# A recurrent attention and expert kernel: second routing, score additions and the last projections moved

## The chip, the cores and the metric

The kernel runs on one core of a Trainium2 chip. The metric is the device time of one execution in microseconds (us), lower is better. The engines are TensorE (PE in the rows), VectorE (DVE), ScalarE (ACT), GpSimd (POOL) and SyncE (SP), which issues most of the transfers; PEld is TensorE loading weights.

## The reference

The input x has 32 x 256 tokens of 128 features, 64 tiles of 128 tokens. In short:

```python
xn = layernorm(x)
qkvw = xn @ w_qkvw                      # q, k, v, w: features split in 4 x 4 parts
attn = softmax((q @ k.T) * 2 ** -0.5)   # 16 x 16 per group, 2 channels per head
s = (attn @ v) * w @ w_out
expert = argmax(xn @ centroids.T)       # one of 8 experts for each token
alpha = sigmoid(sum(xn * centroids[expert]))
h = layernorm(xn) * gamma[expert] + beta[expert]
y = xn + relu(h @ W1[expert].T + b1[expert]) @ W2[expert].T + b2[expert]
out = x + s * silu(alpha * y + (1 - alpha) * xn)
```

The attention is a softmax over 16 keys for each of 16 queries, for very many small groups, with two channels to a head: it is elementwise work on wide tiles more than matrix products. The experts' layer is computed for the chosen expert only, so tokens are sorted by expert ("routing") and scattered into tiles in DRAM.

## The kernel before, in words

**Opening (to about 62 us).** The 64 token tiles are normalised in 8 groups. The normalised rows go to z_dram; a second normalisation goes into XH. Router scores are computed group by group. Routing is done on VectorE in two halves of 32 tiles: route_max (maximum, one-hot), route_ahead, then route_first or route_second (prefix sums to slots), which end in a semaphore route_ready. GpSimd scatters each tile's rows to their slots in xs_dram by indirect transfers, `scatter(t)`, t from 0 to 63. TensorE transposes the weights of the experts (transpose_w, eight for W1, then eight for W2), ScalarE copies them back (evac_w, L718). In between TensorE multiplies W1 by beta for a bias (L1057), ScalarE scales W1 by gamma (L781), and VectorE adds the bias (L1394); each of the last two increments w1_ready.

**Rounds.** The attention runs in 32 rounds n = 0 to 31 (NS = 32), in four groups of eight. The 128x2048 tile of scores of round n is made by product_a (into EXY, L1290) and product_b (into the single buffer Bb, L1298), which must be added. For the first three rounds (DVE_ADDS = 3) VectorE adds them itself (add_on_vector, L1307). For the others GpSimd issues an accumulating transfer of Bb onto EXY (add_score, L569), and product_b(n), which overwrites Bb, waits until the transfer of n - 1 has landed. Then halve (four steps, L1324) finds a maximum, subtract (L1332) takes it off and increments s_ready, ScalarE takes the exponential (exp, L742), exp_v (two operations, L1344) multiplies by the values and increments ev_ready, TensorE sums over keys (sum_parts, L999, 128 records), ScalarE copies the sums (evac_parts, L792), TensorE finishes (sum_quads, L1011), and VectorE divides and weighs (invert L1352, weigh L1358, result L1369, which increments f_ready).

In iteration n VectorE's loop does product_a(n + 3), product_b(n + 3), halve(n + 2) mixed with invert, weigh and result of n - 1, subtract(n + 2), and exp_v(n + 1).

**Experts.** FFN lists how many of 72 expert tiles each round takes on TensorE and ScalarE (ffn_tile: L1016, L1024, L1031, L1034 and L748, L755, L762). The results are added to z_dram by GpSimd's add_y (L556). Rounds 27 and 28 have three tiles each, rounds 29 to 31 none.

**GpSimd's list.** It is one list in order: 27 scatters (SCATTER_FIRST = 64 - 37), then for each round an add_score(n + 3), up to two add_y, the round's SCATTERS (7, 7, 5, 3, ...), and the remaining add_y. A wait at its head holds back all that is queued behind it.

**End.** The attention's results are projected with w_out in 16 units of two rounds. Units 0 to 11 go in groups of four; the last four are "alone": `one_oT` transposes a unit (L870, 128 records), ScalarE copies it, `project_alone` (L980) multiplies it into all four banks of part_ps, and ScalarE copies that. part_ps is also where sum_parts writes, so sum_parts of the next round waits for the copy, and project_alone waits for evac_parts. Units 12, 13 and 14 are done in rounds 27, 29 and 31, unit 15 behind the last round. order(n) gives where in a round the late work, the parts (sums) and the quads stand: the middle part of a round is a loop m = 0 to 3, with an expert tile at each m as long as there are any. The gates, silu of z (gate, L730, a table load of ScalarE when it follows an exponential), and the products of gate and projection (product, L1414, and L1420, which adds x for units 10 to 15) are spread over the last rounds by GATES and PRODUCTS. ring_uses lists the order in which two PSUM banks are used; TensorE and ScalarE follow it.

## Time and profile before

| | us |
|---|---|
| median of 3 runs | 583.72 |
| lowest, highest | 581.18, 585.0 |
| the profiled execution, its own time | 583.17 |
| its span, first to last instruction | 581.3 |
| VectorE busy | 554.1 |
| TensorE busy | 475.7 |
| ScalarE busy | 362.6 |
| GpSimd busy | 313.8 |

The profiled execution's time holds the span and 1.9 us around it. Busy times of several engines overlap. Times in the rows are from the start of the span.

### The profile page before, as it was taken

What the parts mean: (1) busy time and instruction counts of PE and PEld (TensorE: products, weight loads), DVE (VectorE), ACT (ScalarE), POOL (GpSimd) and SP (SyncE); (2) the same over time, 40 slices, a digit from 0 to 9 for tenths busy, and PEclk for the clock granted to TensorE, in tenths of its full rate; (3) what the DMA queues carried; (4) which work ended last, traced back from release to release, by engine and by line L of the source; (5) the groups of instructions that cost most, each with busy time, mean ns of one, the idle gap of its engine ahead of it and who ended that gap; (6) DMA issues with size and microseconds to landing.
All of it is one profiled execution on the core that took longest, in us unless ns stands there. A gap on an engine that the chain in (4) does not pass through costs nothing.

```text
span 581.3 us, 18906 instructions
## 1 busy us (share of the span) xinstructions
PE 475.7 (82%) x7575; PEld 362.5 (62%) x7575; DVE 554.1 (95%) x703; ACT 362.6 (62%) x860; POOL 313.8 (54%) x249
## 2 busy tenths in 40 slices
PE   1666767259899999989899989898988898989855
PEld 1445665226677767767677767676766676776534
DVE  6997999999999999999999999999999999999776
ACT  3787443434866666767766667586666575656562
POOL 4578888788788888624244252222442522545152
PEclk9898756787999999999999999999999999989786
DMA  9999925656779878676688686666776866668799
GB/s 245 293 371 323 330 99 182 151 127 144 163 153 223 181 161 172 155 147 131 136 195 181 130 176 127 122 126 123 149 154 121 173 139 129 134 134 186 212 198 209
DMA packets 88821, 101.79 MB, mean 175 GB/s; under 512 B 6624, under 2 KB 71712, under 8 KB 84896
## 3 DMA queue, kind: packets, MB, share of 16 engines
q0 software_dynamic: 22832, 46.82, 43.3%
q1 hardware_dynamic: 65808, 53.73, 33.0%
q8 instruction: 62, 1.02, 0.7%
q14 instruction: 23, 0.19, 0.1%
q10 hardware_dynamic: 96, 0.03, 0.0%
HBM read 45.87 MB, written 28.47 MB: 128 GB/s over the span
## 4 chain that ended last, share of the span: by engine, by line
DVE 47%; PE 21%; issue 15%; ACT 7%; DMA 5%; POOL 2%; SPq 1%; ACTq 0%; DVEq 0%
DVE EXY L1344 13%; DVE Bb L1298 8%; DVE EXY L1290 7%; PE part_ps L999 7%; DVE WW L1324 7%; PE bank L1024 3%; PE bank L1034 3%; DVE WW L1352 2%; DMA WW<-w_dram 2%; PE bank L870 2%; PE bank L875 1%; DMA z_dram<-EXY 1%; DVE EXY L1307 1%; DVE EXY L1149 1%; PE bank L1011 1%
## 5 line engine op out<-in xcount | busy, mean ns | idle before, releaser
L556 POOL DMA_INDIRECT z_dram<-XH x72 | 131.0, 1819 | 47.6 <-ACT XH L762 29.6
L999 PE MATMUL part_ps<-EXY,ident 32*32 32x384 f32 x4096 | 127.1, 523 | 26.5 <-DVE EXY L1344 22.3
L1344 DVE TENSOR_TENSOR EXY<-EXY,VW 128x2048 f32<-128x2048 f32 x64 | 143.6, 2284 | 2.5 <-ACT EXY L742 2.5
L550 POOL DMA_INDIRECT xs_dram<-XH,slot x64 | 109.8, 1715 | 19.5 <-issue 19.5
L999 PEld LDWEIGHTS part_ps<-EXY,ident 32*32 32x32 f32 x4096 | 70.2, 106 | 73.6 <-issue 28.8
L569 POOL DMA_DIRECT2D EXY<-Bb x29 | 27.6, 950 | 150.2 <-DVE Bb L1298 150.2
L755 ACT ACTIVATE WW<-bank,WW 128x128 f32<-128x128 f32 x288 | 82.1, 370 | 36.1 <-PE bank L1024 36.1
L1024 PE MATMUL bank<-WW 128*128 128x128 f32 x576 | 79.0, 280 | 11.1 <-ACT WW L755 7.5
L792 ACT ACTIVATE parts<-part_ps 128x1536 f32<-128x1536 f32 x32 | 46.3, 1448 | 61.9 <-PE part_ps L999 61.9
L1034 PE MATMUL bank<-WW 128*128 x576 | 82.5, 287 | 0.6 <-ACT WW L755 0.6
L1024 PEld LDWEIGHTS bank<-WW 128*128 128x128 f32 x576 | 71.7, 195 | 14.9 <-issue 10.6
L1298 DVE TENSOR_TENSOR Bb<-QK 128x2048 f32<-128x2048 f32 x32 | 73.1, 2284 | 3.3 <-DMA z_dram<-EXY 3.3
L1290 DVE TENSOR_TENSOR EXY<-QK 128x2048 f32<-128x2048 f32 x32 | 73.1, 2284 | 0.0
L1034 PEld LDWEIGHTS bank<-WW 128*128 128x128 f32 x576 | 70.6, 193 | 2.8 <-issue 0.8
L875 PEld LDWEIGHTS bank<-wq,xnT 128*128 128x128 f32 x512 | 61.8, 197 | 16.4 <-issue 11.7
L875 PE MATMUL bank<-wq,xnT 128*128 128x128 f32 x512 | 68.5, 287 | 2.0 <-ACT QK L649 0.9
L1332 DVE TENSOR_TENSOR EXY<-EXY,WW 128x2048 f32<-128x2048 f32 x30 | 68.8, 2292 | 1.0
L742 ACT ACTIVATE EXY<-EXY 128x2048 f32<-128x2048 f32 x32 | 61.2, 1913 | 12.1 <-DVE EXY L1332 12.1
L1324 DVE TENSOR_TENSOR WW<-WW 128x512 f32<-128x512 f32 (+2 forms) x90 | 40.0, 445 | 0.1
L762 ACT ACTIVATE XH<-bank,XH 128x128 f32<-128x128 f32 x72 | 27.2, 378 | 19.2 <-PE bank L1034 14.5
L1352 DVE RECIPROCAL WW<-bank 128x128 f32<-128x128 f32 x32 | 30.4, 951 | 7.4 <-PE bank L1011 7.4
L1324 DVE TENSOR_TENSOR WW<-EXY 128x1024 f32<-128x1024 f32 x30 | 36.6, 1220 | 0.0
(178 smaller groups left out, 624.9 us busy)
## 6 DMA issues: line engine op xcount, KB each, us to landing
EXY<-Bb POOLq DMA_DIRECT2D x29, 1024.0 KB, 8.2
WW<-w_dram SPq DMA_DIRECT2D x72, 258.0 KB
xs_dram<-Bb POOLq DMA_DIRECT2D x6, 780.0 KB, 9.7
XH<-xs_dram SPq DMA_DIRECT2D x72, 65.0 KB, 2.7
z_dram<-EXY SPq DMA_DIRECT2D x8, 512.0 KB, 6.6
out<-in_L_attn_x SPq DMA_DIRECT2D x8, 512.0 KB, 11.8
EXY<-in_L_attn_x SPq DMA_DIRECT2D x7, 512.0 KB, 5.3
x_bg<-in_L_attn_x SPq DMA_DIRECT2D x6, 512.0 KB
```

What stands on the lines that cost most here:

```text
L550: pool.indirect_dma_start(out=xs_dram, out_offset=bass.IndirectOffsetOnAxis(ap=slot[:, t:t + 1], axis=0), in_=xhat[:, home(t), :], in_offs ...
L556: pool.indirect_dma_start(out=z_dram, in_=ysb[:, k % NYS, :], in_offset=None, out_offset=bass.IndirectOffsetOnAxis(ap=xs[:, k % NXS, D + 1 ...
L755: act.activation(hT[:, k % 2, c, :], hT_ps[:, c * P:(c + 1) * P], ACT.Relu, bias=w1slot[:, k % NW1, F + c:F + c + 1]).then_inc(h_ready, 1)
L875: ins = pe.matmul(dst[:, h * NR * C:(h + 1) * NR * C], tok[:, hh * j + h, :], wq[:, i * NR * C:(i + 1) * NR * C], start=True, stop=True)
L999: ins = pe.matmul(part_ps[cols, i, 0:3 * N], ident[rows, rows], triple(n)[rows, :, key * N:(key + 1) * N], start=(g == 0), stop=(g == H // ...
L1024: ins = pe.matmul(hT_ps[:, c * P:(c + 1) * P], w1slot[:, k % NW1, c * P:(c + 1) * P], xsT[:, k % 2, :], start=True, stop=True)
L1034: ins = pe.matmul(y_ps, hT[:, k % 2, c, :], W2s[:, bass.ds(e * F + c * P, D)], start=False, stop=(c == FC - 1))
L1290: return dve.tensor_tensor(view(triple(n)[:, e_at(n), :]), queries(QK[:, m, 0, 0, p0:p0 + HP, :]), keys(QK[:, m, 0, 1, p0:p0 + HP, :]), AL ...
L1298: dve.tensor_tensor(view(Bb[:, :]), queries(QK[:, m, 1, 0, p0:p0 + HP, :]), keys(QK[:, m, 1, 1, p0:p0 + HP, :]), ALU.mult).then_inc(prod_r ...
L1324: own.inc(dve.tensor_tensor(top[:, 0:half], src[:, 0:half], src[:, half:2 * half], ALU.max))
L1332: dve.tensor_tensor(s.rearrange("p (g n) -> p g n", g=H), s.rearrange("p (g n) -> p g n", g=H), top[:, 0:N].unsqueeze(1).broadcast_to([P, ...
L1344: ins = dve.tensor_tensor(view(triple(n)[:, ev_at(n) + d, :]), view(triple(n)[:, e_at(n), :]), keys(VW[:, m, d, 0, p0:p0 + HP, :]), ALU.mult)
```

## The change

- VectorE: route_max(1) moves ahead of the wait for z_dram's stores. Only score 0 is added by VectorE. The order becomes product_b(0), the addition, halve and subtract 0, product_a(1), product_b(1), route_ahead(1), exp_v(0), route_second, the bias, product_a(2), product_b(2), halve and subtract 1. In round 0 exp_v(1) stands between product_a(3) and product_b(3).
- GpSimd: add_score(1) is issued ahead of scatter 9, add_score(2) ahead of scatter 17.
- ScalarE: exp(1) comes behind the copies of the second eight weights. TensorE waits for w1_ready before round 0.
- The lone units 12, 13, 14 are done in rounds 27, 28 and 30 (`ALONE_AT`): one_oT behind the round's first expert tile, sum_quads at m = 1, the projection at m = 2. Round 30 has ten gates and round 31 nine products, one more each.

```diff
-DVE_ADDS = 3
+DVE_ADDS = 1
+EARLY_ADDS = {9: 1, 17: 2}
...
+ALONE_AT = {NS - 5: FIRST_ALONE, NS - 4: FIRST_ALONE + 1, NS - 2: FIRST_ALONE + 2}
...
-GATES = {NS - 3: 3, NS - 2: 9, NS - 1: 2}
-PRODUCTS = {NS - 2: 2, NS - 1: 8}
+GATES = {NS - 3: 3, NS - 2: 10, NS - 1: 2}
+PRODUCTS = {NS - 2: 2, NS - 1: 9}
...
 def unit_alone(n):
-    return (n - 3) // 2 if n % 2 and (n - 3) // 2 >= FIRST_ALONE else None
+    return ALONE_AT.get(n)
...
+def alone_step(unit):
+    return min([n for n in ALONE_AT if ALONE_AT[n] == unit] + [NS - 1])
...
 def order(n):
-    if n == NS - 1:
+    if unit_alone(n) is not None:
         return 2, -1, 1
-    if late_uses(n) or unit_alone(n) is not None:
+    if late_uses(n):
         return 1, -1, 2
     return 0, -1, 1
...
             for t in range(SCATTER_FIRST):
+                if t in EARLY_ADDS:
+                    add_score(EARLY_ADDS[t])
                 scatter(t)
             later = iter(range(SCATTER_FIRST, NT))
             done = 0
             for n in range(NS):
-                if n < NS - DVE_ADDS:
-                    add_score(n + DVE_ADDS)
+                if n + 3 < NS:
+                    add_score(n + 3)
...
-            exp(1)
             for u in range(E, 2 * E):
                 evac_w(u)
+            exp(1)
...
                         if m < len(ffn):
                             ffn_tile(ffn[m])
+                        if m == 0 and alone is not None:
+                            evac("one_oT", alone, 0, next_bank("one_oT", alone, 0))
...
                 pe.wait_ge(proj_ready, unit)
-                pe.wait_ge(part_ready, min(2 * unit + 4, NS))
+                pe.wait_ge(part_ready, alone_step(unit) + 1)
...
-                if n % 2 == 0 and unit_alone(n - 1) is not None:
+                if unit_alone(n - 1) is not None:
                     pe.wait_ge(proj_ready, unit_alone(n - 1) + 1)
...
             pe.wait_ge(route_ready, 2)
+            pe.wait_ge(w1_ready, 2)
...
+            route_max(1)
             dve.wait_ge(xhat_pool, NG)
             for n in range(NXN):
                 dve.wait_ge(xn_out[n], 16 * ((NG + NXN - 1 - n) // NXN))
-            for n in range(2):
-                if n:
-                    product_a(n, n)
-                else:
-                    dve.wait_ge(zeroed, 16 * (FT // FILL))
-                product_b(n, n)
-                add_on_vector(n)
-                if n == 0:
-                    route_max(1)
-                else:
-                    route_ahead(1)
...
+            dve.wait_ge(zeroed, 16 * (FT // FILL))
+            product_b(0, 0)
+            add_on_vector(0)
+            halve_and_subtract(0)
+            product_a(1, 1)
+            product_b(1, 1)
+            route_ahead(1)
+            exp_v(0, 0)
+            exp_v(0, 1)
             route_second()
...
-            exp_v(0, 0)
-            exp_v(0, 1)
             product_a(2, 2)
             product_b(2, 2)
-            add_on_vector(2)
-
+            halve_and_subtract(1)
...
                 if n + 3 < NS:
                     product_a(n + 3, (n + 3) % NQ)
+                    if n == 0:
+                        exp_v(1, 0)
+                        exp_v(1, 1)
                     product_b(n + 3, (n + 3) % NQ)
...
-                if n + 1 < NS:
+                if 0 < n < NS - 1:
                     exp_v(n + 1, 0)
                     exp_v(n + 1, 1)
```

TensorE's list has the same move as ScalarE's (one_oT at m = 0), and ring_uses too. halve_and_subtract(n) is the four halving steps and the subtraction of before, as a function.

## Rows read from the trace of the kernel before

**Rows 1.** The page's part 1: busy time, share of the span, instructions of each engine.
```profile
PE 475.7 (82%) x7575; PEld 362.5 (62%) x7575; DVE 554.1 (95%) x703; ACT 362.6 (62%) x860; POOL 313.8 (54%) x249
```

**Rows 2.** The view of waits: VectorE's, between 95 and 530 us.
```profile
DVE WW L1352 <- PE bank L1011: 0.9, 1, 0.9
DVE EXY L1344 <- ACT EXY L742: 0.2, 1, 0.2
```

**Rows 3.** VectorE's timeline from 58 us on: start, time, instruction, [idle before].
```profile
58.89 2.29 DVE L1298 TENSOR_TENSOR Bb<-QK 128x2048 f32<-128x2048 f32 x1 [3.27 <-DMA z_dram<-EXY]
...
63.54 0.42 DVE L1166 TENSOR_REDUCE OO<-OO 128x32 f32<-128x256 f32 x1
...
65.71 1.22 DVE L1324 TENSOR_TENSOR VW<-EXY 128x1024 f32<-128x1024 f32 x1
...
75.20 2.29 DVE L1307 TENSOR_TENSOR EXY<-EXY,Bb 128x2048 f32<-128x2048 f32 x1
...
82.84 0.16 DVE L1240 TENSOR_SCALAR OO<-OO 128x8 f32<-128x8 f32 x1
...
98.04 2.29 DVE L1298 TENSOR_TENSOR Bb<-QK 128x2048 f32<-128x2048 f32 x1
...
104.90 2.28 DVE L1298 TENSOR_TENSOR Bb<-QK 128x2048 f32<-128x2048 f32 x1
107.10 1.22 DVE L1324 TENSOR_TENSOR WW<-EXY 128x1024 f32<-128x1024 f32 x1
...
109.86 2.29 DVE L1332 TENSOR_TENSOR EXY<-EXY,WW 128x2048 f32<-128x2048 f32 x1
...
118.68 2.29 DVE L1298 TENSOR_TENSOR Bb<-QK 128x2048 f32<-128x2048 f32 x1
```

**Rows 4.** GpSimd's timeline: a scatter beside wide work, one beside narrow, a score addition.
```profile
71.91 1.90 POOL L550 DMA_INDIRECT xs_dram<-XH,slot  x1 [0.30 <-issue]
...
85.32 0.95 POOL L550 DMA_INDIRECT xs_dram<-XH,slot  x1 [0.30 <-issue]
...
107.49 0.97 POOL L569 DMA_DIRECT2D EXY<-Bb  x1 [1.68 <-DVE Bb L1298]
```

**Rows 5.** Line L569 (the score additions) between 100 and 180 us.
```profile
DMA to landing us min/median/max: 7.1/7.9/8.5
```

**Rows 6.** The same line over the whole span.
```profile
DMA to landing us min/median/max: 7.1/8.2/10.2
```

**Rows 7.** TensorE's timeline: the bias products.
```profile
66.61 13.65 PE L1057 MATMUL part_ps<-OO,WW 128*128 128x1 f32 x64
```

**Rows 8.** ScalarE's timeline: the last copies of the weights' second half.
```profile
92.39 1.23 ACT L718 ACTIVATE WW<-bank 128x512 f32<-128x512 f32 x2 [0.35 <-PE bank L948]
```

**Rows 9.** TensorE's timeline in rounds 28 to 31.
```profile
533.83 0.85 PE L1011 MATMUL bank<-parts,quad 128*32 128x384 f32 x8
...
543.85 2.09 PE L980 MATMUL part_ps<-XH,OO 32*128 32x128 f32 x32 [0.71 <-ACT OO L649]
545.87 1.51 PE L1011 MATMUL bank<-parts,quad 128*32 128x384 f32 x8
547.30 4.84 PE L999 MATMUL part_ps<-EXY,ident 32*32 32x384 f32 x128
...
557.38 4.79 PE L999 MATMUL part_ps<-EXY,ident 32*32 32x384 f32 x120 [2.34 <-DVE EXY L1344]
...
566.81 1.30 PE L1011 MATMUL bank<-parts,quad 128*32 128x384 f32 x8
```

**Rows 10.** ScalarE's timeline in round 30.
```profile
549.60 1.28 ACT L742 ACT_TABLE_LOAD   x1
...
556.51 2.17 ACT L730 ACTIVATE WW<-WW 128x512 f32<-128x512 f32 x4
```

**Rows 11.** VectorE's timeline in round 30 and at the end.
```profile
547.44 0.96 DVE L1352 RECIPROCAL WW<-bank 128x128 f32<-128x128 f32 x1 [2.23 <-PE bank L1011]
...
577.70 0.69 DVE L1420 TENSOR_TENSOR xnT<-xnT,Bb 128x512 f32<-128x512 f32 x1
```

More of the change, by code:

```diff
@@ L147, in ring_uses @@
         uses += step_uses(n)
-        uses += [("one_oT", unit_alone(n), 0)] if unit_alone(n) is not None else []
         for m in range(MOST):
@@ L152, in ring_uses @@
                 uses += [("y", at + m, 0)]
+            if m == 0 and unit_alone(n) is not None:
+                uses += [("one_oT", unit_alone(n), 0)]
             if m == late:
@@ L807, in _ @@
                     alone = unit_alone(n)
-                    if alone is not None:
-                        evac("one_oT", alone, 0, next_bank("one_oT", alone, 0))
                     ffn = ffn_tiles(bg, q)
@@ L1078, in _ @@
                     alone = unit_alone(n)
-                    if alone is not None:
-                        fill("one_oT", alone, 0, next_bank("one_oT", alone, 0))
                     late, sums, quads = order(n)
@@ L1085, in _ @@
                             ffn_tile(ffn[m])
+                        if m == 0 and alone is not None:
+                            fill("one_oT", alone, 0, next_bank("one_oT", alone, 0))
                         if m == late:
@@ L1370, in result, with halve_and_subtract @@
                                   VW[:, q // 2, :, 1, HP * (q % 2):HP * (q % 2) + HP, :], ALU.mult).then_inc(f_ready, 1)
-            dve.wait_ge(xhat_pool, NG)
-            for n in range(NXN):
-                dve.wait_ge(xn_out[n], 16 * ((NG + NXN - 1 - n) // NXN))
-            for n in range(2):
-                if n:
-                    product_a(n, n)
-                else:
-                    dve.wait_ge(zeroed, 16 * (FT // FILL))
-                product_b(n, n)
-                add_on_vector(n)
-                if n == 0:
-                    route_max(1)
-                else:
-                    route_ahead(1)
+            def halve_and_subtract(n):
                 halved = None
@@ L1389, in _ @@
                 subtract(n, halved)
+            route_max(1)
+            dve.wait_ge(xhat_pool, NG)
+            for n in range(NXN):
+                dve.wait_ge(xn_out[n], 16 * ((NG + NXN - 1 - n) // NXN))
+            dve.wait_ge(zeroed, 16 * (FT // FILL))
[7 more added lines that the diff above has]
+            exp_v(0, 1)
             route_second()
@@ L1394, in _ @@
             dve.tensor_tensor(w1v[:, :, F:], out_ps[:, 0:E * FC].rearrange("p (e c) -> p e c", e=E),
-                      b1T.rearrange("p (e c) -> p e c", e=E), ALU.add).then_inc(w1_ready, 1)
-            exp_v(0, 0)
-            exp_v(0, 1)
+                              b1T.rearrange("p (e c) -> p e c", e=E), ALU.add).then_inc(w1_ready, 1)
             product_a(2, 2)
             product_b(2, 2)
-            add_on_vector(2)
+            halve_and_subtract(1)
             def product(u):
```

## The prediction

> **What bounds the kernel now.** I read the page's busy shares first. VectorE is busy for 554.1 of 581.3 us and TensorE for 475.7 [rows 1]; the reader is to see that one engine's work nearly fills the span. Next I read VectorE's waits between 95 and 530 us: 0.9 and 0.2 us in all [rows 2]. So in that stretch every microsecond by which VectorE starts round 1 earlier or later comes out again at round 28, unless another engine falls behind. The change can gain only ahead of that stretch, where work is taken from VectorE, and behind it, where VectorE waits for others again. Then I read the timelines around both ends: VectorE's and GpSimd's from 58 to 125 us, and those of TensorE, ScalarE and VectorE from 540 us on.
>
> The sum is made against the profiled execution, 583.17 us (span 581.3), which lies 0.55 below the median of the runs, 583.72.
>
> **Front: what VectorE loses in work.** It idles 3.27 us ahead of product_b(0) at 58.89 for the stores of z_dram, so it is free at 55.62 [rows 3]. route_max(1) stands from 63.54 to 65.71, 2.17 us; moved into that wait it ends at 57.8 and is hidden, if ScalarE's last score copy is there by 55.6. Two additions leave VectorE. One is a wide operation of 2.29 us [rows 3] and a step of some 2.3 us, so 4.6 us. Together VectorE's work ahead of round 1 falls by 6.8 us.
>
> The rest moves without a price as far as I can bound it. TensorE's bias products, 13.65 us from 66.61 [rows 7], start behind route_max(1)'s result at 65.8; now they start when the first eight weight transposes are over, near 63.5, and end near 77.2. exp_v(0) now lies ahead of the second routing and ends near 77.8, so route_second finds its prefix sums there; up to 0.5 us if not. ScalarE's exp(1) moves behind the last eight weight copies. These end at 93.6 [rows 8] and now about 3 us earlier, while its scores are only ready at 95.7 (below). exp(1) then takes about 1.9 us and exp_v(1) asks for it at 97.9, behind product_a(3): 0 to 0.5 us, I take 0. TensorE's new wait for w1_ready holds back sum_parts(0) until about 87, behind it all of TensorE's queue; before, sum_parts(0) waited for exp_v(0) until 95.9, so the wait costs nothing.
>
> **Front: what the two transfers do to GpSimd's queue.** This is the step that decides. GpSimd runs one list in order. Before, it issues 27 scatters and then add_score(3), at 107.49 [rows 4]. Now add_score(1) stands ahead of scatter 9 and add_score(2) ahead of scatter 17, and each waits for VectorE's product_b of the same number. Queued behind add_score(2) are scatters 17 to 26, ten of them, and then add_score(3), for which VectorE's product_b(4) waits: it overwrites Bb, which that transfer reads.
>
> When is product_b(2) there? Before, it starts at 98.04 [rows 3]. Ahead of it vanish route_max (2.17), the addition of score 1 (2.33 with its step) and halve and subtract of score 1, which now come later: 2.76 us from 107.10 to 109.86 [rows 3] and 2.20 for the subtraction, 4.96. So it starts at 98.04 - 9.46 = 88.6 and ends at 90.9. GpSimd has reached that place some 4 us before: scatter 16 goes out at 85.32 [rows 4], and the addition placed at scatter 9 costs about as much as the narrower work beside the scatters gives back. It waits, issues at 90.9 + 0.3 = 91.2, and is free for scatter 17 at 92.5 (0.97 and 0.30 between).
>
> How long do ten scatters take? A scatter takes 0.95 us beside narrow operations of VectorE, and 1.90 beside a 128x2048 operation with two SBUF inputs; with the 0.30 between two, one goes out each 2.20 us [rows 4], which is also VectorE's pace with such operations. In the whole timeline a scatter that starts inside a wide operation ends 0.83 to 0.88 us after it, and one that starts outside takes about 0.95. VectorE's list from 88.6 is product_b(2), halve(1) from 90.8, subtract(1) 93.5, product_a(3) 95.7, exp_v(1) 97.9 and 100.1, product_b(3) 102.4, halve(2) 104.6, subtract(2) 107.3, product_a(4) 109.5 to 111.8. By that rule the scatters start at 92.5, 93.8, 97.0, 99.2, 101.4, 103.6, 105.8, 107.1, 108.4 and 110.7, and the last ends at 112.6. add_score(3) goes out at 112.9. If scatter 24 falls just inside the subtraction, it is 114.2.
>
> The additions between 100 and 180 us land 7.1 to 8.5 us after issue, median 7.9 [rows 5]. So product_b(4), which VectorE could start at 111.7, starts at 112.9 + 7.9 = 120.8: a new wait of 9.1 us. Before, it starts at 118.68 [rows 3]. The gain of 6.8 less 9.1 is a loss of about 2.2 us (bounds: 112.9 + 7.1 = 120.0, a loss of 1.3; 114.2 + 10.2, the slowest landing of the whole span [rows 6], = 124.4, a loss of 5.7). I take the median, since GpSimd's neighbours are the same. Behind that wait GpSimd has caught up, since its scatters are short while VectorE idles; product_b(5) finds its transfer landed some 4 us ahead, and the rounds go on at their pace.
>
> On this contention the Trainium skill (SBUF — State Buffer, "Who interferes with whom") says two things: that a VectorE instruction with two SBUF inputs contends with a GpSimd instruction that reads SBUF, which the 1.90 beside the 0.95 of [rows 4] bears out; and, marked as inferred, that a tensor_tensor does not hold up the writing of DMA descriptors. By the second alone scatters would not stretch here; the measured 1.90 us goes against it for scatters, which read their offsets. If it held, the case below called "the queue keeps up" would be the result.
>
> **Tail.** All times here are in the frame of before; the 2.2 us are added at the end. Before, one_oT(13) and project_alone(13) stand in round 29 between sum_parts(29) and sum_quads(29): the projection runs from 543.85, sum_quads at 545.87 [rows 9], and VectorE waits 2.23 us [rows 11]. Now round 29 has neither. But round 28 gets one_oT(13) ahead of sum_quads(28) and its projection ahead of sum_parts(29), and round 30 gets one_oT(14) and project_alone(14).
> Round 28: behind sum_parts(28), TensorE has a tile (2.3), one_oT(13) (2.6 to 4.6), a tile (2.3) and then sum_quads(28), at about 536 to 537 where it was at 533.83 [rows 9]. VectorE reaches invert(28) near 535 and waits 1 to 2 us. From invert(28) to the end of exp_v(30) it needs 9.4 us, so exp_v(30) ends at about 545.9; it was at 545.2 (547.44 less the wait of 2.23) [rows 11].
> Round 30: sum_parts(30) 4.84, one_oT(14) about 4.6 (what lies between sum_parts(31), 557.38 and 4.79, and 566.81 in [rows 9]), sum_quads(30) 1.3 to 1.5, the projection 2.09 [rows 9], and 0.6 for ScalarE's copy ahead of sum_parts(31): 13.4 us, so sum_parts(31) starts at 559.3, where it was at 557.38 after a wait for VectorE [rows 9]. It ends at 564.1. ScalarE now has ten gates between that copy and evac_parts(31): a table load of 1.28 and ten times 0.54 (2.17 for four) [rows 10], 6.7 us, so until about 566.0. Its copy of the parts (1.45) ends at 567.4 and sum_quads(31) starts there, 0.6 later than its 566.81 [rows 9].
> From there on something goes away: before, one_oT(14) stood between sum_parts(31) and sum_quads(31), and VectorE had six products of about 1.4 us left behind result(31), until 578.4 [rows 11]. Now it has five, and TensorE's path sets the end: sum_quads 1.3, VectorE's three steps 1.8, one_oT(15) 3.0, copy 0.6, projection 2.1, last product and sum 1.4, to 577.6. That is 0.8 earlier; I take 0.5 of it, since the accumulating stores of the first ten units end close behind. Bounds: 2 us gained if round 28 makes no wait, 3 us lost if one_oT and tiles take their longer forms.
>
> **Sum.** 583.17 + 2.2 - 0.5 = 584.9, and 0.55 more against the median: 585.4 us. One per cent, 5.8 us, is about what a measurement of this kernel can tell from no change.
>
> **Rivals.**
> *The queue keeps up.* Were the scatters not stretched, ten would take 12.5 us, and add_score(3) would go out when product_b(3) is ready, at 104.6 + 0.3; it lands at 112.8 and VectorE waits 1.1 us instead of 9.1. For it: the shortest scatter row is 0.95, and while VectorE idles they are short. Against it: the 1.90 rows come at every wide operation. Then 583.72 - 6.8 + 1.1 - 0.5 = 577.5 us.
> *The lone units hold up the end* (the slower side). With one_oT(13) at 4.6 and tiles at 2.9, sum_quads(28) comes near 540 instead of 536.5, exp_v(30) ends 4 us later than I say, and round 30's chain hangs on it. It decides from the point where sum_quads(28) comes after 537. Price: 4 us more at sum_parts(31), with round 30's own items in their long forms another 1.5. For it: TensorE has no cover in rounds 27 to 30 and its clock may fall. Against it: the same items are moved, not added, and sum_parts(29) is 0.5 us late at most in my walk. Then 585.4 + 5.0 = 590.4 us.
> *Routing is not hidden*, because the last scores come late. VectorE starts product_b(0) up to 2.2 us later, and the queue's list is shifted with it: 587.6 us.
> *A half of the queue's delay*: one or two of the ten scatters fall beside narrow work, 2.2 us each: 581 to 583 us.
>
> **Chances.** Forecast 0.55 (own range 583 to 588.5); half of the delay 0.11 (581 to 583); queue keeps up 0.17 (577.5, just below the bound); lone units 0.12; routing not hidden 0.05. Faster by over 1% (below 577.9): 0.17. Slower by over 1% (above 589.6): 0.13. Within: 0.70. The range takes in the rival on the fast side and most of the one on the slow side: 577 to 590.
>
> **What would show it.** Right: a wait of 8 to 11 us of VectorE at product_b(4) for the transfer into EXY, with add_score(3) issued at 112 to 115 us; add_score(2) issued near 91 after GpSimd idled 4 to 5 us; no wait at product_b(3) and less than 0.5 at exp_v(1); route_max(1) at 55.6; sum_parts(31) gated by the projection of unit 14, and evac_parts(31) by the gates. Wrong: scatters of 0.95 beside wide operations, or add_score(3) out before 108; a wait of VectorE between rounds 2 and 27; sum_quads(28) later than 538.

## The result and the profile after

The changed kernel takes 586.12 us, median of 20 runs (584.17 to 589.53); the kernel before 582.38 in its 20 runs (580.13 to 586.49). The ratio is 1.0053, 95% interval [1.0037, 1.0068]: half a per cent slower, inside the one per cent that was called no change, but clear of 1. The ratio is worth 3.1 us, the two medians stand 3.7 apart; the experiments below go by ratios. The forecast was 585.4 us. The profiled execution took 587.22 us, span 585.3; before 583.17 and 581.3.

VectorE's timeline in the changed kernel, to be held against [rows 3] (product_b is L1310 here, exp_v L1356, route_max L1178):

```profile
57.66 0.41 DVE L1178 TENSOR_REDUCE OO<-OO 128x32 f32<-128x256 f32 x1
...
60.46 2.29 DVE L1310 TENSOR_TENSOR Bb<-QK 128x2048 f32<-128x2048 f32 x1 [0.55 <-DMA z_dram<-EXY]
...
99.49 4.49 DVE L1356 TENSOR_TENSOR EXY<-EXY,VW 128x2048 f32<-128x2048 f32 x2
103.89 2.28 DVE L1310 TENSOR_TENSOR Bb<-QK 128x2048 f32<-128x2048 f32 x1
...
121.41 2.29 DVE L1310 TENSOR_TENSOR Bb<-QK 128x2048 f32<-128x2048 f32 x1 [8.06 <-DMA EXY<-Bb]
```

route_max of the second half has taken the place of the wait for z_dram (3.27 us before, 0.55 now). There is no wait at exp_v(1) or product_b(3), and one of 8.06 us at product_b(4), where VectorE had none. product_b(0) starts at 60.46, 1.57 later than before. In the other kernels it came between 58.5 and 60.6, before's own order included (60.61 in e2_tail_only), so I count that as variation between runs and measure from there: product_b(4) comes 60.95 us behind product_b(0), before 59.79. That is +1.16.

GpSimd's timeline over the same stretch; L559 is a scatter, L578 a score addition:

```profile
92.70 0.95 POOL L578 DMA_DIRECT2D EXY<-Bb  x1 [1.68 <-DVE Bb L1310]
93.96 1.19 POOL L559 DMA_INDIRECT xs_dram<-XH,slot  x1 [0.30 <-issue]
95.45 2.75 POOL L559 DMA_INDIRECT xs_dram<-XH,slot  x1 [0.30 <-issue]
...
107.31 0.96 POOL L559 DMA_INDIRECT xs_dram<-XH,slot  x1 [0.31 <-issue]
...
112.28 1.90 POOL L559 DMA_INDIRECT xs_dram<-XH,slot  x1 [0.30 <-issue]
114.18 0.99 POOL L578 DMA_DIRECT2D EXY<-Bb  x1
...
116.78 0.96 POOL L559 DMA_INDIRECT xs_dram<-XH,slot  x1 [0.30 <-issue]
```

Ten scatters stand between add_score(2) at 92.70 and add_score(3) at 114.18. Beside VectorE's wide operations they take 1.90 to 2.75 us, beside narrow ones 0.96 to 1.19 (0.96 at 107.31), and 0.96 again while VectorE waits (116.78). From 114.18 to the start of product_b(4) is 7.2 us.

VectorE's view of waits from 50 to 582 us:

```profile
DVE Bb L1310 <- DMA EXY<-Bb: 8.1, 1, 8.1
DVE WW L1364 <- PE bank L1022: 3.5, 2, 2.6
DVE EXY L1356 <- ACT EXY L753: 3.0, 1, 3.0
DVE XH L1424 <- ACT WW L741: 2.5, 2, 2.1
```

The second, third and fourth rows (TensorE's sum_quads, ScalarE's exp and its gates) all lie in the last 35 us. The row of L741, the gates, is the one to note. The end of the kernel in TensorE's timeline (L1010 sum_parts, L1022 sum_quads, L881 one_oT), against [rows 9]:

```profile
530.01 2.02 PE L881 MATMUL bank<-perm_q,OO 32*32 32x32 f32 x128
...
534.59 0.85 PE L1022 MATMUL bank<-parts,quad 128*32 128x384 f32 x8
...
546.78 5.71 PE L1010 MATMUL part_ps<-EXY,ident 32*32 32x384 f32 x115 [2.19 <-DVE EXY L1356]
...
558.05 0.27 PE L881 MATMUL bank<-perm_q,OO 32*32 32x32 f32 x2 [3.51 <-issue]
...
562.59 5.04 PE L1010 MATMUL part_ps<-EXY,ident 32*32 32x384 f32 x128 [0.81 <-ACT OO L660]
570.45 0.85 PE L1022 MATMUL bank<-parts,quad 128*32 128x384 f32 x8 [2.83 <-ACT parts L803]
```

ScalarE's timeline there (L741 gates, L803 evac_parts):

```profile
562.46 1.28 ACT L741 ACT_TABLE_LOAD   x1
...
566.89 2.17 ACT L741 ACTIVATE x_bg<-x_bg 128x512 f32<-128x512 f32 x4
568.98 1.42 ACT L803 ACTIVATE parts<-part_ps 128x1536 f32<-128x1536 f32 x1
```

So sum_parts(31) hangs on the projection of unit 14 and sum_quads(31) on the gates, as forecast. What was not forecast is at the stores. VectorE's wait for the gates and its last row, GpSimd's accumulating stores, and SyncE's stores with its wait for VectorE, one fence each. A row with x2 or x7 runs from the first instruction's start to the last one's end, and for an engine that only issues it takes in the waits between:

```profile
564.42 0.69 DVE L1424 TENSOR_TENSOR XH<-XH,WW 128x512 f32<-128x512 f32 x1 [2.11 <-ACT WW L741]
...
579.20 0.69 DVE L1430 TENSOR_TENSOR xnT<-xnT,Bb 128x512 f32<-128x512 f32 x1
```

```profile
562.60 1.28 POOL L572 DMA_DIRECT2D out<-XH  x1 [10.19 <-DVE XH L1424]
565.40 9.13 POOL L572 DMA_DIRECT2D out<-XH  x7 [1.53 <-DVE XH L1424]
```

```profile
570.56 4.42 SPq L489 DMA_DIRECT2D out<-XH  x2
...
579.92 1.12 SPq L489 DMA_DIRECT2D out<-xnT  x1
```

```profile
SPq L489 <- DVE XH L1430: 3.6, 1, 3.6
```

The view of line L489, SyncE's six stores, from issue to landing:

```profile
DMA to landing us min/median/max: 4.7/5.7/6.6
```

The same stores in the kernel before, GpSimd first, then SyncE, then the view of SyncE's line L480:

```profile
560.01 10.44 POOL L563 DMA_DIRECT2D out<-XH  x8 [6.79 <-DVE XH L1414]
```

```profile
571.44 1.73 SPq L480 DMA_DIRECT2D out<-XH  x2
...
578.42 0.37 SPq L480 DMA_DIRECT2D out<-xnT  x1
```

```profile
DMA to landing us min/median/max: 2.5/3.7/5.0
```

Products wait for gates, the gates for ScalarE's copy of the projection, so seven of the eight accumulating stores go out from 565.40 instead of in one row from 560.01 to 570.45. Counted from round 28's product_b, the last of the eight is issued at 46.7 and lands at 58.1 (before, 44.4 and 55.6), while VectorE's last operation ends at 56.4 (57.5): it lands 1.7 us behind that end, where it landed 1.9 ahead of it.

The row of 4.42 us is no slow issue: each of SyncE's first two stores is issued in 0.38 us in both kernels, and the row holds 3.6 us in which the second one waits for its product, which now comes behind result(31). What is slower is the landing. The last store, which the end waits for, takes 1.12 us to issue instead of 0.37 and lands 4.7 us after its start instead of 2.5 (the lowest figure of each view). VectorE's last operation ends 5.41 us ahead of the span's end, before 2.91. Counted from round 28's product_b, VectorE ends 1.1 us earlier than before (56.40 against 57.48), and the span 1.4 later (61.81 against 60.39).

The 4.0 us between the two spans are thus 1.57 of variation ahead of product_b(0), 1.16 of front, -0.15 in the rounds between and 1.42 of tail.

### The profile page after: what moved, and what is told of

The parts are those of the page before. It is cut to its first block, busy times and chain, and to the rows that moved or that the text cites. A ratio compares the mean times of both kernels' runs of the same rounds, so it can differ in the third digit from the quotient of the medians.

```text
span 585.3 us, 18904 instructions
## 1 busy us (share of the span) xinstructions
PE 474.6 (81%) x7575; PEld 361.1 (62%) x7575; DVE 549.6 (94%) x701; ACT 363.6 (62%) x860; POOL 314.7 (54%) x251
## 3 DMA queue, kind: packets, MB, share of 16 engines
q8 instruction: 62, 1.02, 0.7%
## 4 chain that ended last, share of the span: by engine, by line
DVE 45%; PE 21%; issue 15%; DMA 7%; ACT 6%; POOL 5%; SPq 1%; DVEq 0%; ACTq 0%
DVE EXY L1356 13%; DVE Bb L1310 8%; DVE EXY L1302 7%; PE part_ps L1010 7%; DVE WW L1336 6%; POOL xs_dram L559 4%; PE bank L1045 3%; DVE WW L1364 3%; PE bank L1035 3%; DMA WW<-w_dram 2%; DMA z_dram<-EXY 1%; PE bank L886 1%; DMA EXY<-Bb 1%; PE bank L1022 1%; PE bank L881 1%
## 5 line engine op out<-in xcount | busy, mean ns | idle before, releaser
L565 POOL DMA_INDIRECT z_dram<-XH x72 | 133.1, 1848 | 37.7 <-ACT XH L773 19.1
L1356 DVE TENSOR_TENSOR EXY<-EXY,VW 128x2048 f32<-128x2048 f32 x64 | 143.5, 2284 | 3.1 <-ACT EXY L753 3.0
L1010 PE MATMUL part_ps<-EXY,ident 32*32 32x384 f32 x4096 | 124.3, 516 | 14.7 <-DVE EXY L1356 7.2
L559 POOL DMA_INDIRECT xs_dram<-XH,slot x64 | 106.7, 1668 | 19.5 <-issue 19.5
L578 POOL DMA_DIRECT2D EXY<-Bb x31 | 29.5, 952 | 158.5 <-DVE Bb L1310 158.5
L1010 PEld LDWEIGHTS part_ps<-EXY,ident 32*32 32x32 f32 x4096 | 69.2, 105 | 58.8 <-issue 25.0
L1310 DVE TENSOR_TENSOR Bb<-QK 128x2048 f32<-128x2048 f32 x32 | 73.1, 2285 | 8.6 <-DMA EXY<-Bb 8.1
L886 PEld LDWEIGHTS bank<-wq,xnT 128*128 128x128 f32 x512 | 64.4, 204 | 22.5 <-issue 11.8
L886 PE MATMUL bank<-wq,xnT 128*128 128x128 f32 x512 | 71.3, 295 | 8.0 <-ACT QK L660 6.6
L803 ACT ACTIVATE parts<-part_ps 128x1536 f32<-128x1536 f32 x32 | 46.3, 1446 | 41.9 <-PE part_ps L1010 41.8
L1022 PE MATMUL bank<-parts,quad 128*32 128x384 f32 x256 | 28.8, 521 | 22.1 <-DVE OO L1381 17.8
```

Of the source, the lines that this page charges most:

```text
L559: pool.indirect_dma_start(out=xs_dram, out_offset=bass.IndirectOffsetOnAxis(ap=slot[:, t:t + 1], axis=0), in_=xhat[:, home(t), :], in_offs ...
L565: pool.indirect_dma_start(out=z_dram, in_=ysb[:, k % NYS, :], in_offset=None, out_offset=bass.IndirectOffsetOnAxis(ap=xs[:, k % NXS, D + 1 ...
L886: ins = pe.matmul(dst[:, h * NR * C:(h + 1) * NR * C], tok[:, hh * j + h, :], wq[:, i * NR * C:(i + 1) * NR * C], start=True, stop=True)
L1010: ins = pe.matmul(part_ps[cols, i, 0:3 * N], ident[rows, rows], triple(n)[rows, :, key * N:(key + 1) * N], start=(g == 0), stop=(g == H // ...
L1310: dve.tensor_tensor(view(Bb[:, :]), queries(QK[:, m, 1, 0, p0:p0 + HP, :]), keys(QK[:, m, 1, 1, p0:p0 + HP, :]), ALU.mult).then_inc(prod_r ...
L1356: ins = dve.tensor_tensor(view(triple(n)[:, ev_at(n) + d, :]), view(triple(n)[:, e_at(n), :]), keys(VW[:, m, d, 0, p0:p0 + HP, :]), ALU.mult)
```

## The experiments

The front is the moved routing with the two transfers, the tail the placement of the lone units with gates and products. All kernels compute the whole reference. "Profile" below means one profiled execution of the kernel named. In this table the wait is that of VectorE at product_b(4); the next four columns are us from the start of round 28's product_b to the start of sum_quads(28), to VectorE's last end, to the landing of GpSimd's last accumulating store (in the table: last add lands) and to the span's end.

| kernel | ratio, 95% | wait | sum_quads(28) | VectorE ends | last add lands | span ends |
|---|---|---|---|---|---|---|
| before | 1 | none | 12.9 | 57.5 | 55.6 | 60.4 |
| changed | 1.0053 [1.0037, 1.0068] | 8.06 | 11.1 | 56.4 | 58.1 | 61.8 |
| e1 front only | 1.0008 [0.9981, 1.0034] | 8.06 | 9.8 | 56.6 | 55.8 | 60.0 |
| e2 tail only | 1.0041 [1.0019, 1.0062] | none | 16.6 | 57.0 | 60.0 | 63.8 |
| e3 | 1.0007 [0.9982, 1.0032] | 3.52 | 11.1 | 54.5 | 56.4 | 60.1 |
| e4 | 1.0014 [0.9993, 1.0035] | 2.02 | 11.0 | 54.0 | 56.1 | 59.8 |
| e5 | 0.9994 [0.9974, 1.0014] | 1.15 | 9.9 | 55.7 | 53.9 | 58.6 |
| e6 | 1.0064 [1.0042, 1.0085] | 11.86 | 9.8 | 54.4 | 52.6 | 57.9 |
| e7 | 1.0036 [1.0013, 1.0058] | 8.08 | 16.6 | 58.5 | 58.7 | 62.5 |
| e8 | 1.0027 [0.9993, 1.0061] | 2.73 | 13.2 | 57.0 | 57.5 | 61.6 |
| e9 | 1.0034 [1.0013, 1.0055] | 8.13 | 11.1 | 55.6 | 53.8 | 58.4 |
| e10 | 1.0073 [1.0048, 1.0098] | 1.97 | 17.0 | 60.2 | 58.9 | 63.0 |
| e11 | 1.0059 [1.0033, 1.0085] | 8.1 | 16.3 | 60.2 | 59.5 | 64.2 |
| e12 | 1.0022 [1.0003, 1.0041] | 8.1 | 9.9 | 55.9 | 53.8 | 58.6 |

The gap between VectorE's last end and the span's follows the landing. In the eight profiles in which GpSimd's last accumulating store lands ahead of VectorE's end, the gap is 2.7 to 4.0 us; in the six in which it lands behind, 4.0 to 6.7, and the widest, in e2, goes with the latest landing, 3.0 us behind. e8 is among the six though its tail is that of the kernel before, so the placement is not the only thing that can bring it about.

**e1, the front alone, and e2, the tail alone.** Each is the kernel before with one half of the diff.

```diff
 e1: front
-DVE_ADDS = 3
+DVE_ADDS = 1
+EARLY_ADDS = {9: 1, 17: 2}
 e2: tail
+ALONE_AT = {NS - 5: FIRST_ALONE, NS - 4: FIRST_ALONE + 1, NS - 2: FIRST_ALONE + 2}
-GATES = {NS - 3: 3, NS - 2: 9, NS - 1: 2}
+GATES = {NS - 3: 3, NS - 2: 10, NS - 1: 2}
```

> The changed front (routing hidden, scores 1 and 2 by transfer) with the end of before. Queue theory: VectorE does 6.8 us less and waits about 8 us at product_b(4) for add_score(3), issued 21.5 us after add_score(2) because ten scatters stand between them; net +1.3 us, ratio to before 1.002 (1.000 to 1.004). Rival, the end is harmless and the whole measured loss of 3.1 us lies in the front: ratio 1.005. Rival, the queue wait is made good by the idle time it gives to others: ratio 0.99.

> The end of the changed kernel (lone units 12, 13, 14 in rounds 27, 28, 30; ten gates, nine products) with the front of before. By my prediction's tail: -0.5 us, ratio 0.999. By the profile of the changed kernel, whose last VectorE instruction comes 1.1 us earlier against the rounds but whose last store lands 2.5 us later behind it, since the first ten units' accumulating stores go out 4 us later: +1 to +2 us, ratio 1.002 to 1.003. If the whole loss is in the end: 1.005.

Measured: 1.0008 [0.9981, 1.0034] and 1.0041 [1.0019, 1.0062]. The halves add to the whole (1.0049 against 1.0053). Most of the loss is in the tail: 2.4 us by e2, 2.6 by changed less e1, and not the gain of 0.5 that I predicted. The front costs some 0.5 us, and no loss at all lies within e1's interval, though the wait that was expected is there.

The profiles say the same if they are averaged, which one needs to do, as the same tail ends anywhere between 59.8 and 63.8. Four kernels have the changed tail (changed, e2, e3, e4), four have that of before with every tile in its place (before, e1, e5, e6). VectorE ends at 55.5 on average with the changed tail and at 56.0 with the other, and the span 5.9 and 3.2 us behind it: 0.6 gained, 2.7 lost.

**e3, the second score added by VectorE again; e4, three scatters fewer ahead of add_score(3).**

```diff
 e3
-EARLY_ADDS = {9: 1, 17: 2}
+EARLY_ADDS = {9: 1}
             product_b(2, 2)
+            add_on_vector(2)
 e4
-SCATTERS = (7, 7, 5, 3, 3, 3, 3, 3, 3)
+SCATTERS = (7, 7, 5, 3, 3, 3, 3, 3, 3, 3)
```

> The changed kernel with score 2 added by VectorE again (2.3 us more work), so GpSimd no longer stops ahead of scatter 17. Queue theory: GpSimd goes on from about 91.3 instead of 93.9, add_score(3) goes out 2 to 3 us earlier, VectorE asks 2.3 us later and waits about 3.5 us instead of 8.1; product_b(4) starts about 2 us earlier than in the changed kernel: ratio to before 0.002 to 0.004 lower than the changed kernel's 1.005, about 1.002, although VectorE does more work. Rival, VectorE's work is what counts: 2.3 us more, ratio 1.009.

> The changed kernel with three of the 27 early scatters taken out of the first list and issued in round 9 (24 first, SCATTERS with a tenth entry of 3). Queue theory: add_score(3) goes out about 5.5 us earlier (three scatters, two of them 2.2 and one 1.25), the wait at product_b(4) is about 3 us instead of 8.1; the time falls 4 to 5 us below the changed kernel: ratio to before 0.997 (0.995 to 0.999). Rival, the transfer or VectorE's own order sets that wait: it stays 8 us, ratio 1.005. Rival, the queue is full in all of rounds 1 to 8 and the wait comes back at product_b(5) or (6): ratio 1.003 to 1.005.

e3 gives VectorE 2.3 us more work and is faster than the changed kernel: 1.0007. Its timeline, and a second wait that was not there:

```profile
118.08 2.29 DVE L1312 TENSOR_TENSOR Bb<-QK 128x2048 f32<-128x2048 f32 x1 [3.52 <-DMA EXY<-Bb]
...
276.78 4.50 DVE L1360 TENSOR_TENSOR EXY<-EXY,VW 128x2048 f32<-128x2048 f32 x2 [1.54 <-ACT EXY L753]
```

e4's timeline:

```profile
114.81 2.29 DVE L1310 TENSOR_TENSOR Bb<-QK 128x2048 f32<-128x2048 f32 x1 [2.02 <-DMA EXY<-Bb]
...
264.33 2.29 DVE L1302 TENSOR_TENSOR EXY<-QK 128x2048 f32<-128x2048 f32 x1 [1.73 <-ACT QK L660]
...
276.57 4.50 DVE L1356 TENSOR_TENSOR EXY<-EXY,VW 128x2048 f32<-128x2048 f32 x2 [1.65 <-ACT EXY L753]
```

Three scatters fewer take 6.0 us from the wait, two for each, so the queue is its cause. But e4's time misses what I expected: product_b(4) comes 54.92 us behind product_b(0), 4.9 earlier than before, and by round 12 nothing of it is left. exp_v(12) starts at 276.57 there, 276.78 in e3 and 276.20 before, each time behind ScalarE; before, VectorE's wait there was 0.18 us. In e4 part of this is TensorE's clock: the granted clock is 0.83 from 250 to 260 us, where it is 1.00 before and in e3. In e3 it is the other chain itself that is just as late.

e3 and e4 carry the changed tail whole, and lose 0.4 and 0.8 us in all where e2 loses 2.4. The intervals overlap, but what the tail costs is not fixed better than that.

**e5, the routing moved, both scores on VectorE; e6, the front alone with three scatters more ahead.**

```diff
 e5: front with
-DVE_ADDS = 1
-EARLY_ADDS = {9: 1, 17: 2}
+DVE_ADDS = 3
+EARLY_ADDS = {}
 e6: front with
-SCATTERS = (7, 7, 5, 3, 3, 3, 3, 3, 3)
+SCATTERS = (7, 7, 5, 3, 3, 3, 3, 3)
```

> The new order of VectorE's front with scores 1 and 2 added by VectorE again (no early add_score), and the end of before: what is left is route_max(1) in the wait for stores and exp_v(0), exp_v(1) moved forward. VectorE does 2.2 us less than before and should not wait at product_b(4), since GpSimd never stops. If VectorE's front were worth its time to the end: ratio to before 0.996. By what the front-only, second-score and scatter runs showed (VectorE's operation of round 11 at 276.6 to 278 us whatever the front gave, because ScalarE's exponential behind TensorE's and ScalarE's expert tiles of rounds 7 to 11 is late): the gain stops there, ratio 0.998 to 1.000, with a wait of 1 to 2.5 us near 276.

> The front-only kernel with three more scatters ahead of add_score(3) (30 instead of 27, the last three of round 8 gone). Queue theory: the three stand in the queue while VectorE already waits, so each costs 1.25 us and not 2.2: the wait at product_b(4) grows from 8.1 to about 11.9 us, and the time by 3.8 us against the front-only kernel: ratio to before about 1.007. If the wait were set by something else than the length of the list between the two additions: unchanged, 1.001.

e6's wait, from VectorE's view of waits:

```profile
DVE Bb L1302 <- DMA EXY<-Bb: 11.9, 1, 11.9
```

Three scatters add 3.8 us of wait and 0.56% of time against e1, 3.3 us. So what the front loses comes out at the end; what it gains doesn't: e5, whose VectorE has the moved routing for nothing, stays at 0.9994, with 1.15 us given back at product_b(4) and 1.02 in a wait for ScalarE at 276.04.

**e8, room made for the front's gain.** Front only, three scatters later, and one of TensorE's tiles from round 7 to round 22.

```diff
-SCATTERS = (7, 7, 5, 3, 3, 3, 3, 3, 3)
+SCATTERS = (7, 7, 5, 3, 3, 3, 4, 4, 4)
-[2, 3, 3, 3, 3, 4] + ... + [2, 2, 2, 2, 3, 3, 2, 4]
+[2, 3, 3, 3, 3, 3] + ... + [2, 2, 2, 2, 3, 3, 3, 4]
```

> The front-only kernel (end of before) with both bounds behind the front moved: three of the 27 early scatters go to rounds 6, 7 and 8, so add_score(3) goes out 6 us earlier and the wait at product_b(4) is 2 us; and one expert tile of round 7 goes to round 22, 2.9 us less for TensorE and ScalarE ahead of round 11. Theory (two bounds one behind the other, GpSimd's list at round 1 and the tiles up to round 11): the front's gain reaches the end, 4 to 5 us less than before, ratio 0.992 (0.990 to 0.995). Rival, a third bound at the same place: GpSimd's additions in rounds 6 to 9, now with one scatter more each, come late and VectorE waits there 1 to 4 us: ratio 0.998. With the tiles' bound untouched it would be 0.998 to 1.000.

It missed: 1.0027 [0.9993, 1.0061], an interval too wide to rank it. Its profile shows three bounds in a row:

```profile
114.81 2.29 DVE L1302 TENSOR_TENSOR Bb<-QK 128x2048 f32<-128x2048 f32 x1 [2.73 <-DMA EXY<-Bb]
...
273.72 4.49 DVE L1348 TENSOR_TENSOR EXY<-EXY,VW 128x2048 f32<-128x2048 f32 x2 [1.49 <-ACT EXY L745]
...
523.10 0.96 DVE L1356 RECIPROCAL WW<-bank 128x128 f32<-128x128 f32 x1 [1.25 <-PE bank L1014]
...
544.96 0.96 DVE L1356 RECIPROCAL WW<-bank 128x128 f32<-128x128 f32 x1 [1.90 <-PE bank L1014]
```

The tile let VectorE reach 273.72 instead of 276, and then TensorE was late at 523 and 545. The nine runs lie in two groups, four up to 583.56 us and five from 585.73, and the profiled one is of the lower; why is open.

**e7, four gates ahead of the copy of one_oT(14); e11, gates and products of the kernel before.** Both on the changed kernel.

```diff
 e7
-GATES = {NS - 3: 3, NS - 2: 10, NS - 1: 2}
+EARLY_GATES = {NS - 2: 4}
+GATES = {NS - 3: 3, NS - 2: 6, NS - 1: 2}
 e11
-GATES = {NS - 3: 3, NS - 2: 10, NS - 1: 2}
-PRODUCTS = {NS - 2: 2, NS - 1: 9}
+GATES = {NS - 3: 3, NS - 2: 9, NS - 1: 2}
+PRODUCTS = {NS - 2: 2, NS - 1: 8}
```

> The changed kernel with four of the ten gates of round 30 placed ahead of ScalarE's copy of one_oT(14), where it idled 4.1 us, six behind the projection. Theory of the end: VectorE's products no longer wait 2.1 and 0.35 us for gates, the eight accumulating stores of GpSimd end 3 to 4 us earlier, evac_parts(31) comes 1 to 1.5 us earlier, and the 5.4 us between VectorE's last operation and the end of the span fall to about 3: 2.5 to 4 us less than the changed kernel, ratio to before 0.999 to 1.001. Rival, the extra microseconds of the end belong to the projection in round 30 itself (PSUM held until 562): no more than 1 us less, ratio 1.004.

> The changed kernel with only the numbers of gates and products put back (9 and 8 for 10 and 9). Theory of round 30's projection: one gate less ahead of evac_parts(31) gives back at most 0.5 us and the six products behind result(31) cost VectorE 1.4 us more: no change within the measurement, ratio 1.003 to 1.006. If the tenth gate and the product with x (its store by SyncE goes out among GpSimd's) cause the late end: ratio 1.001 to 1.002.

In e7 VectorE no longer waits for gates, the eight stores are one row again (from 562.48, 10.44 us), and the span ends 4.01 us behind VectorE. Its time, 1.0036, is 1.0 us below the changed kernel's, but the intervals overlap. That its gap is smaller than the changed kernel's 5.41 shows little: VectorE ends 2.1 us later, and the last accumulating store lands no earlier (58.7 against 58.1). e11 changed nothing in the time, as expected. What both show besides is in TensorE's timeline; here e7's, which has the changed kernel's TensorE instructions in the same order:

```profile
530.12 1.43 PE L884 MATMUL bank<-perm_q,OO 32*32 32x32 f32 x84
534.04 0.88 PE L884 MATMUL bank<-perm_q,OO 32*32 32x32 f32 x44 [2.49 <-issue]
534.85 2.08 PE L1038 MATMUL bank<-WW 128*128 128x128 f32 x8
...
538.52 0.85 PE L1025 MATMUL bank<-parts,quad 128*32 128x384 f32 x8
```

The stretch behind the break there, and the stretch at the same place in the changed kernel, which has no break (from:to, us, TensorE's busy time and matmuls, granted clock, share and GB/s of the DMA engines):

```profile
535.00:538.00 3.00, 3.00 (x15) 0.50 0.92 262
```

```profile
533.00:536.00 3.00, 2.81 (x25) 1.00 0.81 127
```

one_oT(13) breaks off for 2.49 us after 84 of its 128 matmuls, for nothing that the profile shows. Behind the break the granted clock is 0.50 (1.2 GHz) for 3 us, where it was 1.00 (2.4 GHz) ahead of it and stays 1.00 in the changed kernel; the tile behind it takes 2.08 us instead of 1.16, and sum_quads(28) comes at 538.52; VectorE waits 3.67 us for it. So the rival's "its clock may fall" came true where the break was. Of eight profiles with unit 13 in round 28 four have that break there (e2, e7, e10, e11: 2.3 to 2.6 us) and four don't (changed, e3, e4, e9).

Where such breaks fall is fixed by the place in TensorE's list, not by the work: from round 28 on they come behind matmul 6737 of the kernel (this one), 6855, 7110, 7237, 7364 or 7491 in every profile, the last four 127 apart, and 7110 lies in sum_parts. That looks like a list handed to the engine in pieces; no run here tests it.

**e9, unit 14 back in round 31; e10, e9 with e5's front and e8's tile; e12, e9 with unit 13 in round 29.** e9 and e12 keep the changed front. All three have the gates and products of the kernel before, which by e11 makes no difference that could be measured.

```diff
 e9
-ALONE_AT = {NS - 5: FIRST_ALONE, NS - 4: FIRST_ALONE + 1, NS - 2: FIRST_ALONE + 2}
+ALONE_AT = {NS - 5: FIRST_ALONE, NS - 4: FIRST_ALONE + 1, NS - 1: FIRST_ALONE + 2}
-GATES = {NS - 3: 3, NS - 2: 10, NS - 1: 2}
-PRODUCTS = {NS - 2: 2, NS - 1: 9}
+GATES = {NS - 3: 3, NS - 2: 9, NS - 1: 2}
+PRODUCTS = {NS - 2: 2, NS - 1: 8}
 e12: gates and products as e9
+ALONE_AT = {NS - 5: FIRST_ALONE, NS - 3: FIRST_ALONE + 1, NS - 1: FIRST_ALONE + 2}
```

> The changed kernel with unit 14 in round 31 again (units 12 and 13 stay in rounds 27 and 28) and the old numbers of gates and products (9 and 8). Theory: the end's loss comes from round 30, where the projection of unit 14 holds back sum_parts(31) and the gates, hence the products and GpSimd's accumulating stores, by 4 to 5 us. Without it the stores start 33 us after round 28's product_b and the gap between VectorE's last operation and the end is 3 us instead of 5.4: 2.6 us less than the changed kernel, ratio to before 0.999 to 1.001, as the front-only kernel or a little less. Rival, the loss is in round 28, where one_oT(13) and its projection stand ahead of sum_quads(28) and sum_parts(29): ratio 1.004 to 1.005.

> The parts that showed no loss together: scores 1 and 2 added by VectorE, routing in the wait for stores, units 12 and 13 in rounds 27 and 28, unit 14 in 31, and one expert tile of round 7 moved to round 22 so that round 11 does not wait. Theory: 1 us from round 11, 1 us from the front against before, and 0 to 1.5 us at the end, ratio to before 0.995 to 0.998. Rival, the tile moved to round 22 makes TensorE late at round 28, as the kernel with room in front showed (VectorE waited 1.25 and 1.9 us there): ratio 1.000.

> The changed kernel with unit 12 still mid-round in round 27, but unit 13 in round 29 and unit 14 in round 31 (gates 9, products 8); against e9_unit_14_in_round_31 it moves unit 13 alone from round 28 to 29. What it is to tell: e9_unit_14_in_round_31 kept 1.0034 though its stores ended as before. Four profiles with unit 13 in round 28 (e2_tail_only, e7_four_gates_earlier, e10_routing_and_unit_13, e11_gates_and_products_as_before) show one_oT(13) split by 2.3 to 2.6 us in which TensorE waits for nothing shown, tiles at 2.08 us instead of 1.06 behind it, and sum_quads(28) 16 to 17 us behind round 28's product_b; four others (after, e3_second_score_on_vector, e4_three_scatters_later, e9_unit_14_in_round_31) don't. Theory (unit 13 in round 28 meets that gap where nothing covers it, in a part of the executions): with unit 13 in round 29, sum_quads(28) comes at 10 to 13 us, and the ratio falls to 0.999 to 1.0015, that of the front alone. Rival (round 28 isn't it, the rest comes from unit 12 in round 27 or from elsewhere): the ratio stays at 1.003 to 1.004.

e9's profile is what I expected of it: stores at 558.80 in one row, an end gap of 2.75 us, 58.4 us from round 28 on. Its time, 1.0034 [1.0013, 1.0055], gave back less than half of the loss. (Its profiled execution, 582.34 us, is 1.9 below its median of 584.25 and may flatter it.) e10 missed altogether: 1.0073. Ahead of 253 us TensorE breaks off for 1.56 us, the granted clock is 0.76 from 250 to 260 and 0.90 from 260 to 270, and exp_v(12) comes at 279.42, later than in any other kernel with both scores on VectorE; then comes the break in round 28 and this wait in VectorE's timeline:

```profile
542.44 0.96 DVE L1364 RECIPROCAL WW<-bank 128x128 f32<-128x128 f32 x1 [4.43 <-PE bank L1022]
```

e12 comes to 1.0022, between what theory (up to 1.0015) and rival (from 1.003) gave, and its interval holds both. No step of the row 1.0053 (changed), 1.0034 (unit 14 back), 1.0022 (unit 13 too), 1.0008 (front only) is wider than its measurement is uncertain; only its ends are apart.

## Why the prediction came out

**Front, mechanism: right.** add_score(2) goes out at 92.70, expected 91.2 plus this run's 1.57 (92.8). The ten scatters end and add_score(3) goes out at 114.18 (114.5 with the same shift), and VectorE waits 8.06 us where I had 9.1: the landing took 0.7 less than the median that I used, and add_score(3) went out 0.3 ahead of the walk. Net +1.16 in the profile against +2.2; timed +0.5 (e1, with an interval from -1.1 to +2.0). Two signs were off without moving the sum: GpSimd idled 1.7 us ahead of add_score(2) and not 4 to 5, as its scatters up to there had been held longer (one for 4.04 us), and route_max(1) began at 57.66 instead of 55.6, behind an opening that was 2 us later in this execution. e4 and e6 move the wait by 6.0 and 3.8 us through three scatters alone, and e3 shortens it with more work for VectorE. The scatters stretched as [rows 4] said, 1.90 beside a wide operation, and took 0.96 with VectorE idle. That goes with the Trainium skill (SBUF — State Buffer, "Who interferes with whom") where it lets a VectorE instruction with two SBUF inputs contend with a GpSimd one that reads SBUF. That the stretched scatters speak against its inferred remark, by which such an instruction leaves the writing of DMA descriptors alone, was my mistake. A score addition has no offsets to read, and add_score(1), issued at 74.89 inside a wide operation (exp_v(0), from 74.84), took 0.97 us, no longer than beside narrow work, while the scatter right behind it took 4.04 (rows in the last section). So the remark agrees with this case, and what is held up is something that a scatter does and a plain transfer doesn't; the reading of its offsets would fit, and no run separates it. The rival that takes scatters as never stretched (577.5 us) is out.

**"Every microsecond by which VectorE starts round 1 earlier or later comes out again at round 28": wrong in one direction.** The sum did not need the other one, but the fast rivals' prices did. VectorE's view of waits [rows 2] shows 0.2 us of waiting for ScalarE in that stretch. I read it as nothing; it marks a place (exp_v(12), 276 us) where another chain was just as late. A delay passes it (e6), a gain ends there (e3, e5, and e4 with TensorE's lower clock on top). By e4, which had 4.9 us in hand at product_b(4) and none at round 12, a queue that kept up would have given no 6 us either.

**Tail: the step that missed.** Predicted -0.5 us, measured +2.4 to +2.6. The path to VectorE's end held: sum_parts(31) hung on the projection, evac_parts(31) on the gates, and VectorE ended 1.1 us earlier against my 0.8. Luck had a part in that. Round 28's wait did not come in this profile (the best bound), so sum_parts(30) began 1.7 us earlier than I said; and round 30 took 15.8 us from there to sum_parts(31) (546.78 to 562.59) instead of 13.4, with 3.51 of break in one_oT(14). What failed is the sentence "I take 0.5 of it, since the accumulating stores of the first ten units end close behind". I had the gates running until 566.0, and did not ask what that does to the products behind them, the accumulating stores behind these, and the landing of SyncE's stores behind those. In the profile that costs 2.5 us at the very end, in the average of four against four 2.7. With unit 14 back in round 31 (e9, e10, e12) the gap is 2.7 to 2.8, and in the six with it in round 30 (changed, e2, e3, e4, e7, e11) 4.0 to 6.7: it comes with that placement. That the timed loss is this gap is not shown: e9 and e12 are without it and still stand at 1.0034 and 1.0022, and e3 and e4 have it at 1.0007 and 1.0014.

**The slower rival, "the lone units hold up the end", is in part what happened.** Its point of decision, sum_quads(28) after 537, is met in four of eight profiles, by the break in one_oT(13) and the lower clock behind it. (Its two prices, 4 and 1.5, make 5.5 us; the sum took 5.0.) How often the timed runs have it is open: e2's profiled execution, with the break, took 589.16 us, the longest of its 12 runs, median 585.41; e7's took 586.23, near its median of 585.58. Why it comes in some kernels and not in others with the same TensorE instructions is open too, and e12 did not separate its price. So the late stores and the break are both seen in profiles, and the share of each in the timed loss is not settled.

**The total.** The level was met within 0.7 us, the difference less well: I forecast 1.7 us more than the kernel before, measured are 3.7 between the medians, 3.1 by the ratio. The front came out 1.7 cheaper and the tail 2.9 to 3.1 dearer than I said, and the kernel before stands 1.3 lower in 20 runs than in the three that the forecast went by. That these cancel to 0.7 is luck. No kernel tried is faster than the one before; e1, e3, e4, e5 and e8 can't be told from it.

## What to carry to other kernels

Before an issue is put into an in-order queue, count what stands between it and the next issue that somebody waits for, each at its price beside the work that will then run: here ten scatters turned 6.8 us of work taken from the busiest engine into a wait of 8. A wait of 0.2 us in a stretch that looks full can mark a second bound: here a gain made ahead of it ended there, while a loss went through. At the end of a kernel follow the last stores, not the last operation: here VectorE ended a microsecond earlier and gained nothing, as the stores ahead of the last one went out and landed over 2 us later, counted from round 28. And a timeline row of several issues is no duration of an issue: look at the single ones and at their landing before calling them slow.

## What the runs showed that I had not expected

- One scatter lasted 4.04 us, over two wide operations of VectorE in a row (exp_v(0), 74.84 to 79.3), twice the 1.90 of the others, while the score addition ahead of it, beside the first of the two, took 0.97. GpSimd's timeline of the changed kernel, then VectorE's:

```profile
74.89 0.97 POOL L578 DMA_DIRECT2D EXY<-Bb  x1 [1.68 <-DVE Bb L1310]
76.16 4.04 POOL L559 DMA_INDIRECT xs_dram<-XH,slot  x1 [0.30 <-issue]
80.51 0.96 POOL L559 DMA_INDIRECT xs_dram<-XH,slot  x1 [0.30 <-issue]
```

```profile
74.84 4.47 DVE L1356 TENSOR_TENSOR EXY<-EXY,VW 128x2048 f32<-128x2048 f32 x2
```

- TensorE's list of 128 small matmuls in one_oT breaks off, in any one round, at the same matmul each time, but for a different time. Right behind sum_parts the break is 0.3 to 2.5 us in rounds 27, 29 and 31 and 2.5 to 3.5 in round 30; in round 28, behind a tile, it is 2.3 to 2.6 or none, and in round 27 behind a tile there was none in any profile.
- A break is paid for twice: after the 2.3 to 2.6 us in round 28 TensorE's granted clock was 0.50 for some 3 to 6 us.
- SyncE's last store landed 4.7 us after its issue in the changed kernel, where GpSimd's last accumulating store was still under way and landed 1.6 us behind that issue, and 2.5 us after it in the kernel before, where that one had landed 1.9 ahead.
